# A bidirectional selective scan with gathered rows: a ring of eight pieces, products of gathered rows in steps 10 to 12, another order at the end

## The chip, the cores and the metric

The kernel runs on all 8 cores of one Trainium2 chip (trn2). The cores don't talk to each other. The metric is the device time of the slowest core, in microseconds (us). TensorE is the matrix engine, VectorE, ScalarE and GpSimd work on elements, and SyncE only issues transfers. In the profile they are PE (PEld for weight loads), DVE, ACT, POOL and SP.

## The reference

For each of 2 images, 256 channels by 4096 pixels, the pixels are put in a "spiral" order by a 4096 x 4096 permutation matrix, normalised over channels, and sent through two state-space blocks, one on the sequence and one on its reverse. The results go through two more permutation matrices and a 1x1 convolution.

```python
x1 = einsum('ij,bcj->bci', spiral_eye, x).transpose(0, 2, 1);  x2 = flip(x1, axis=1)
def mamba(u, ...):
    x, z = split(u @ in_proj, 2)                 # 256 -> 2 x 512
    x = silu(conv_b + causal 4-tap convolution of x)
    dt, B, C = split(x @ x_proj, [16, 32])
    delta = softplus(dt @ dt_w + dt_b)
    h = h * exp(delta * A) + delta * x * B       # for each time step; 512 channels x 16 states
    y = (h * C summed over states) + x * D
    return (y * silu(z)) @ out_proj
m1, m2 = mamba(layernorm(x1), ...), mamba(layernorm(x2), ...)
out = conv_w @ concat(despiral_eye @ m1, despiral_r_eye @ m2) + conv_b
```

## The kernel before

**Shares.** Four cores have one image. Each core computes both scans in full, 4096 time steps by 512 channels, and writes y to DRAM; of the output it makes its own 1024 pixels (8 tiles of 128 rows, NTO).

**Units and steps.** The sequence is cut in chunks of 512 (T). A unit is one chunk in one direction: 16 units, 0 to 7 forward and 8 to 15 backward. A unit has 16 steps (STEPS_PER_UNIT), each for 2 of the 16 states and half of the channels, that is four blocks (BLOCKS) of 128 channels x 512. So there are 256 steps g.

In one step GpSimd multiplies delta * x by two rows of B (L1267, 128x2048). ScalarE makes four exponentials into PSUM (L1132), one a block. VectorE runs four scans (L1334). The products with C are VectorE's for two or three blocks (L1340) and GpSimd's for the rest (L1198), three steps later. TensorE sums over states by adding transposes in y_ps (L809, `sum_block`, again three steps later), and the skip products (L823) start each half unit. The states of h lie in five buffers (RING), so GpSimd's product of step g waits for the sums of step g - 5 (`summed`). SyncE loads two rows of B (L658, two buffers) and two rows of C (L667, four buffers) for each step, broadcast over 128 partitions, 512 KB each. The order on VectorE in a step is: scans 0 and 1, C products 0 and 1, the step sizes of the next unit (L1313, steps 9 and 14 alone), scans 2 and 3, C product 2.

**Products in the background.** All other matmuls are "products", in one order for TensorE (`make`) and ScalarE (`take`), written out by `Plan.step`. A product goes into one of two PSUM banks (g_ps, by its place in the order modulo 2). TensorE waits until the product two before has been taken, and where that one was a "d", until VectorE has made the step sizes from its bank (`delta_ready`). MAKE says how many products TensorE makes ahead of each block's sums: up to two ahead of block 0 and nine ahead of block 2. GRAB says how many ScalarE takes behind each exponential. The products are:

- "f": a matmul with one 128-row tile of a permutation matrix finds the rows' numbers (L727). Tiles 0 to 31 are of spiral_eye, 32 to 47 of the core's share of the despiral matrices. ScalarE turns the result into indices (L897 to L909), and GpSimd gathers the rows by indirect DMA two steps later. VectorE takes moments one step after that, ScalarE normalises one step later.
- "n": the turn (transposes) of a normalised tile; four make the input of one chunk (`TURN_AT`).
- "x", "c", "proj", "d" with four blocks each (proj one): input projection, convolution, the rows dt, B and C, step sizes (steps 0 to 13 of the unit before).
- "w": folds of out_proj with conv_w, unit 0 alone.
- "a", "z", "y", "o" for output tile e: transposes of gathered normalised rows (L748), z (L753), transposes of gathered gated y (L757), output product (L761). Tiles of the forward scan are made in units 7 to 15, those of the backward one partly in unit 15 and partly behind the last step.

**The pieces.** A tile of a permutation matrix comes in four pieces of 512 KB. The first 8 tiles are loaded before the scans. The others go through a ring of EYE_RING buffers in the order `STREAM` (L596, loaded by SyncE at `RELOAD_AT`). A buffer is free when "f" has been made from it or, if the piece is also counted, when ScalarE's count of its zeros is done (L976, one piece a step); its next load is put three steps (RELOAD) behind that. For despiral tiles the counts are at find + 1 to find + 4. For unit 6 on, finds are at steps 7 and 15.

**The end.** Behind the last sums, the last y block is stored; GpSimd gathers the 8 tiles of backward y (L1302) and adds the bias to the forward results (L1306). VectorE multiplies each gathered tile by silu(z) (L1395), TensorE turns it (L853), ScalarE copies it (L1189), TensorE multiplies it (L864) into one of two banks, VectorE adds (L1400) and SyncE stores.

## Time and profile before

| what | us |
|---|---|
| median of 3 runs | 1996.18 |
| lowest, highest | 1994.24, 2000.38 |
| the profiled execution | 1998.4 |
| its span, slowest core (7) | 1996.6 |
| its span, fastest core (5) | 1975.7 |

The profile is of one execution; the span is from the first to the last instruction of a core, and all rows of the next sections are of core 7. Times are us from the start of the span. "L1267" is a line of the kernel; "<-" names what ended a wait. In the windows, PEclk is the clock that TensorE was granted, as a share of 2.4 GHz.

### The profile page before, as it was taken

Reading aid. Unit: us, or ns where it says so; the run is one execution under the profiler, and the core shown is the slowest. Engines: PE = TensorE matmul, PEld = TensorE weight load, DVE = VectorE, ACT = ScalarE, POOL = GpSimd, SP = SyncE. Lnnn points to the kernel's source line nnn. Section 1 sums busy time; section 2 is a strip of 40 time slices with the busy share of each in tenths; the row PEclk is TensorE's granted clock in tenths of the full one; section 3 lists DMA queues with packets and bytes.
Section 4 is the critical chain, followed back from the end, with each engine's and each line's share of the span. In section 5 each row is a group of like instructions: output and inputs, shape, how many; then the busy total and the mean of one; then the engine's idle time right before and its main releaser. Section 6 shows DMA issues by size and latency. Waiting matters only on the chain.

```text
span 1996.6 us, 25042 instructions; the slowest of 8 cores (1975.7 to 1996.6 us)
## 1 busy us (share of the span) xinstructions
PE 1366.6 (68%) x7554; PEld 938.9 (47%) x7554; DVE 1715.2 (86%) x1891; ACT 1447.8 (73%) x3194; POOL 1732.6 (87%) x671
## 2 busy tenths in 40 slices
PE   1766686868677786758576576867757686776665
PEld 1334555545444554435354454545444454445444
DVE  0068899999989999889898998989899998999993
ACT  3467777877868787778777786777778777786752
POOL 0078899999999999999899898899989989999993
PEclk9968896879778786978778697878868787787787
DMA  9769788998989889788888887787878888787552
GB/s 261 246 180 279 213 252 254 256 241 240 257 251 254 236 247 246 223 245 245 232 247 239 224 237 224 232 252 229 243 244 237 224 223 268 220 244 225 172 161 78
DMA packets 149888, 463.22 MB, mean 232 GB/s; under 512 B 19920, under 2 KB 41680, under 8 KB 149744
## 3 DMA queue, kind: packets, MB, share of 16 engines
q1 hardware_dynamic: 141072, 444.59, 77.4%
q0 software_dynamic: 5120, 10.52, 1.7%
q10 hardware_dynamic: 3552, 6.42, 0.9%
q8 instruction: 62, 1.02, 0.2%
q14 instruction: 82, 0.67, 0.1%
HBM read 434.20 MB, written 27.26 MB: 231 GB/s over the span
## 4 chain that ended last, share of the span: by engine, by line
POOL 35%; DMA 20%; issue 17%; PE 15%; DVE 7%; ACT 5%; SPq 1%; POOLq 0%; ACTq 0%; DVEq 0%
POOL arena L1267 22%; DMA arena<-bc_scr 14%; POOL arena L1198 8%; PE y_ps L809 5%; DMA arena<-despiral_dram 4%; DVE da_ps L1334 4%; PE g_ps L791 4%; POOL arena L1207 2%; DVE arena L1340 2%; PE g_ps L796 2%; DMA arena<-spiral_dram 2%; PE g_ps L761 1%; ACT da_ps L1132 1%; DVE arena L1334 1%; PE g_ps L775 1%
## 5 line engine op out<-in xcount | busy, mean ns | idle before, releaser
L1267 POOL TENSOR_TENSOR arena<-arena 128x2048 f32<-128x2048 f32 x256 | 1160.6, 4534 | 107.9 <-PE y_ps L809 73.7
L1334 DVE TENSOR_TENSOR_SCAN da_ps<-da_ps,arena 128x512 f32<-128x512 f32 x708 | 881.6, 1276 | 100.6 <-ACT da_ps L1132 85.9
L809 PE MATMUL y_ps<-arena 128*128 128x128 f32 x4096 | 597.1, 306 | 285.2 <-POOL arena L1198 284.8
L809 PEld LDWEIGHTS y_ps<-arena 128*128 128x128 f32 x4096 | 536.0, 159 | 400.8 <-POOL arena L1198 309.1
L1132 ACT ACTIVATE da_ps<-arena 128x512 f32<-128x512 f32 x1024 | 684.3, 684 | 17.5 <-ACT arena L914 0.5
L1340 DVE TENSOR_TENSOR arena<-da_ps,arena 128x512 f32<-128x512 f32 x708 | 455.2, 673 | 10.2 <-DMA arena<-bc_scr 10.2
L1334 DVE TENSOR_TENSOR_SCAN arena<-da_ps,arena 128x512 f32<-128x512 f32 x316 | 394.9, 1264 | 30.4 <-ACT da_ps L1132 30.3
L1198 POOL TENSOR_TENSOR arena<-arena 128x512 f32<-128x512 f32 (+1 forms) x256 | 390.1, 1524 | 3.1 <-ACT arena L999 3.1
L785 PE MATMUL g_ps<-arena 128*128 128x512 f32 x512 | 239.1, 612 | 4.6 <-ACT arena L924 4.5
L999 ACT ACTIVATE arena<-da_ps 128x2 f32<-128x2 f32 (+1 forms) x452 | 74.9, 166 | 190.7 <-DVE arena L1340 182.6
L976 ACT ACTIVATE arena<-arena 128x1024 f32<-128x1024 f32 x192 | 200.5, 1044 | 0.1
L727 PE MATMUL g_ps<-arena 128*128 128x2 bf16 x1536 | 52.9, 165 | 135.3 <-DMA arena<-despiral_dram 64.0
L785 PEld LDWEIGHTS g_ps<-arena 128*128 128x128 f32 x512 | 95.0, 195 | 105.3 <-issue 98.9
L775 PE MATMUL g_ps<-arena 128*128 128x512 f32 x256 | 131.5, 662 | 11.3 <-ACT arena L924 9.4
L1239 POOL DMA_INDIRECT arena<-x_tok_dram,rows x32 | 31.4, 980 | 104.0 <-ACT arena L905 100.5
L727 PEld LDWEIGHTS g_ps<-arena 128*128 128x128 bf16 x1536 | 50.5, 103 | 148.7 <-DMA arena<-despiral_dram 65.3
L823 PE MATMUL y_ps<-arena 128*128 128x128 f32 x512 | 91.6, 353 | 28.4 <-ACT arena L1020 28.4
L823 PEld LDWEIGHTS y_ps<-arena 128*128 128x128 f32 x512 | 86.8, 262 | 37.2 <-issue 37.0
L796 PE MATMUL g_ps<-arena 16*128 16x512 f32 x128 | 94.5, 875 | 10.6 <-ACT arena L941 7.0
L1006 ACT ACTIVATE arena<-arena 128x1 f32<-128x1 f32 (+1 forms) x256 | 49.1, 192 | 62.7 <-DVE arena L1334 62.7
L791 PE MATMUL g_ps<-arena 128*48 128x512 f32 x128 | 92.2, 887 | 0.0
L775 PEld LDWEIGHTS g_ps<-arena 128*128 128x128 f32 x256 | 52.6, 216 | 70.8 <-issue 55.5
(94 smaller groups left out, 1079.7 us busy)
## 6 DMA issues: line engine op xcount, KB each, us to landing
arena<-bc_scr SPq DMA_DIRECT2D x512, 512.0 KB, 6.6
arena<-spiral_dram SPq DMA_DIRECT2D x216, 512.0 KB, 16.6
arena<-despiral_dram SPq DMA_DIRECT2D x64, 512.0 KB
y_scr<-arena SPq DMA_DIRECT2D x32, 512.0 KB
xt_scr<-arena ACTq DMA_DIRECT2D x8, 512.0 KB, 8.5
xn_scr<-arena SPq DMA_DIRECT2D x32, 128.0 KB, 9.7
arena<-xt_scr SPq DMA_DIRECT2D x8, 512.0 KB
arena<-in_proj_dram SPq DMA_DIRECT2D x2, 512.0 KB, 15.5
```

Of the source, the lines that this page charges most:

```text
L775: m = nc.tensor.matmul(bank, lay.w_in[:, k, col:col + P], moving, start=(k == 0), stop=(k == KD - 1))
L785: m = nc.tensor.matmul(bank, lay.conv_diag[:, j, a], x_pre[:, j, a:a + T], start=(a == 0), stop=(a == TAPS - 1))
L791: m = nc.tensor.matmul(bank[0:W + DTR], lay.w_proj[:, k], xs[n % 2][:, k], start=(k == 0), stop=(k == KI - 1))
L796: m = nc.tensor.matmul(bank, lay.w_dt[W:W + DTR, j * P:(j + 1) * P], proj[W:W + DTR], start=True, stop=True)
L809: m = nc.tensor.matmul(sums_at(q, b % KH), hb[g % RING][:, b, q * P:(q + 1) * P], ident, is_transpose=True, start=False, stop=last, skip_g ...
L823: m = nc.tensor.matmul(sums_at(q, k), xs[n % 2][:, at, q * P:(q + 1) * P], lay.skip_diag[n // NCH][:, at], start=(k == 0 and q % 2 == 0), ...
L976: nc.scalar.activation(piece, piece, ACT.Exp, scale=-3e38, accum_out=lay.zeros[:, p.cell:p.cell + 1]).then_inc(counted, 1)
L1132: nc.scalar.activation(da_ps[:, b], delta(n, k), ACT.Exp, scale=a_neg[n // NCH][:, k, st:st + 1]).then_inc(da_ready, 1)
L1198: nc.gpsimd.tensor_tensor(h, h, c_bc[g % C_RING][:, T:].unsqueeze(1).to_broadcast([P, BLOCKS - first, T]), ALU.mult).then_inc(hc_pool, 1)
L1267: nc.gpsimd.tensor_tensor(hb[g % RING].rearrange("p (s k) t -> p s k t", s=2), both, rows_b, ALU.mult).then_inc(bu_ready, 1)
L1334: nc.vector.tensor_tensor_scan(h, da_ps[:, b], hb[g % RING][:, b], where[:, st, k:k + 1], ALU.mult, ALU.add).then_inc(scanned, 1)
L1340: nc.vector.tensor_tensor(hb[g % RING][:, b], da_ps[:, b], c_bc[g % C_RING][:, b // 2 * T:(b // 2 + 1) * T], ALU.mult).then_inc(hc_vector, 1)
```

## The change

- The ring of pieces has 8 buffers, not 6. The buffers for the start stay 16 in all.
- GRAB goes from (0, 0, 1, 9) to (0, 0, 0, 9): ScalarE takes products behind the fourth exponential of a step alone. The "d" products of steps 8 and 13 and the sums keep their places.
- The finds of tiles 8 to 13 go from steps 1, 3, 5, 7, 11, 15 to 1, 4, 7, 10, 12, 16, and the turns of tiles 8 to 11 from step 12 to step 15.
- For the output tiles of the forward scan: "a" from step 14 to 10, "y" from 12 to 11, "o" from 14 to 12, "z" from 15 to 12; the gather of z's rows from step 11 to 8, the gate from 11 to 10.
- The end: the bias is loaded early into memory of its own; GpSimd adds it ahead of the gathers; the last products go through four banks (two of y_ps, two of g_ps), with TensorE's wait for the last copies of y_ps put in front of all.

```diff
--- before.py
+++ after.py
@@ -40,9 +40,10 @@
 X_RING = 8
 PIECES = 4
 PIECE = NT // PIECES
-EYE_RING = 6
+EYE_RING = 8
 EARLY_TILES = 8
-EARLY_RING = EYE_RING + 10
+BUSY_TILES = EARLY_TILES + 4
+EARLY_RING = EYE_RING + 8
 C_LAG = 3
 SILU_AFTER = 5
 FLAG_UNIT = UNITS - 1
@@ -53,7 +54,7 @@
          7: [("proj", 1)], 8: [("d0", 1), ("d1", 1)], 13: [("d2", 1), ("d3", 1)]}
 MAKE = (2, 0, 9, 0)
 
-GRAB = (0, 0, 1, 9)
+GRAB = (0, 0, 0, 9)
 
 SOFT_AT = {(8, 0): (0, 0), (8, 1): (0, 1), (8, 2): (1, 0), (8, 3): (1, 1), (9, 0): (2, 0), (9, 1): (2, 1),
            (13, 0): (0, 2), (13, 1): (0, 3), (13, 2): (1, 2), (13, 3): (1, 3), (14, 0): (2, 2), (14, 1): (2, 3)}
@@ -75,8 +76,8 @@
 
 def find_steps():
 
-    at = {EARLY_TILES: 1, EARLY_TILES + 1: 3, EARLY_TILES + 2: 5, EARLY_TILES + 3: 7}
-    for i in range(EARLY_TILES + 4, NT):
+    at = {EARLY_TILES + k: step for k, step in enumerate((1, 4, 7, 10, 12, 16))}
+    for i in range(EARLY_TILES + 6, NT):
         n, slot = divmod(i - EARLY_TILES - 2, 4)
         at[i] = n * STEPS_PER_UNIT + (3, 7, 11, 15)[slot]
     for i in range(NT, NEYE):
@@ -88,10 +89,9 @@
 FIND_AT = find_steps()
 
 GATHER_LATER, MOMENTS_LATER, NORM_LATER = 2, 3, 4
-TURN_AT = {i: (i // TC - 2) * STEPS_PER_UNIT + 12 for i in range(EARLY_TILES, NT)}
-
-
-BUSY_TILES = EARLY_TILES + 4
+TURN_AT = {i: (i // TC - 2) * STEPS_PER_UNIT + (15 if i < BUSY_TILES else 12) for i in range(EARLY_TILES, NT)}
+
+
 REREAD_FROM = FIND_AT[NT - 1] + 4
 
 
@@ -162,10 +162,10 @@
 def after_scan_products():
     at = {}
     for e in range(NTO):
-        at.setdefault((NCH - 1 + e) * STEPS_PER_UNIT + 14, []).append(("a", e))
-        at.setdefault((NCH - 1 + e) * STEPS_PER_UNIT + 15, []).append(("z", e))
-        at.setdefault((NCH + e) * STEPS_PER_UNIT + 12, []).append(("y", e))
-        at.setdefault((NCH + e) * STEPS_PER_UNIT + 14, []).insert(0, ("o", e))
+        at.setdefault((NCH - 1 + e) * STEPS_PER_UNIT + 10, []).append(("a", e))
+        at.setdefault((NCH - 1 + e) * STEPS_PER_UNIT + 12, []).append(("z", e))
+        at.setdefault((NCH + e) * STEPS_PER_UNIT + 11, []).append(("y", e))
+        at.setdefault((NCH + e) * STEPS_PER_UNIT + 12, []).insert(0, ("o", e))
     for i in range(NTO):
         at.setdefault(LAST * STEPS_PER_UNIT + SECOND_FROM + i, []).append(("a", NTO + i))
         at.setdefault(LAST * STEPS_PER_UNIT + SECOND_FROM + i + 1, []).insert(0, ("z", NTO + i))
@@ -174,10 +174,10 @@
 
 POST_AT = after_scan_products()
 
-Z_ROWS_AT = {(NCH - 1 + e) * STEPS_PER_UNIT + 11 if e < NTO else LAST * STEPS_PER_UNIT + SECOND_FROM + e - NTO - 1: e
+Z_ROWS_AT = {(NCH - 1 + e) * STEPS_PER_UNIT + 8 if e < NTO else LAST * STEPS_PER_UNIT + SECOND_FROM + e - NTO - 1: e
              for e in range(OUTS)}
 Y_ROWS_AT = {(NCH + e) * STEPS_PER_UNIT + 8: e for e in range(NTO)}
-GATE_AT = {(NCH + e) * STEPS_PER_UNIT + 11: e for e in range(NTO)}
+GATE_AT = {(NCH + e) * STEPS_PER_UNIT + 10: e for e in range(NTO)}
 
 STORE_X_AT = {FIND_AT[i] + 8: i for i in range(EARLY_TILES, NT)}
 STORE_Y_LOW, STORE_Y_HIGH, LOAD_X = 15, 7, 12
@@ -264,6 +264,7 @@
         self.state = [c.take(DS * KI).rearrange("p (s k) -> p s k", s=DS) for _ in range(DIRS)]
         self.z_turned = c.take(KD * P).rearrange("p (k n) -> p k n", k=KD)
         self.z_first = c.take(DIN)
+        self.bias = c.take(DIM)
 
         late = c.take(NTO * DIM + 2 * DIN)
         self.got = late[:, 0:NTO * DIM].rearrange("p (i n) -> p i n", i=NTO)
@@ -295,7 +296,6 @@
         e = Carve(hb_words)
         self.last_rows = e.take(NTO * DIN).rearrange("p (i n) -> p i n", i=NTO)
         self.last_turned = e.take(NTO * DIN).rearrange("p (i k n) -> p i k n", i=NTO, k=KI)
-        self.bias = e.take(DIM)
         self.out_sb = self.x_in_words.rearrange("p (i n) -> p i n", i=NTO)
 
 
@@ -566,6 +566,10 @@
 
         return 2 * (i + 1) + max(0, i + 1 - NT - NTO)
 
+    def last_bank(i):
+
+        return (g_ps if i % 4 >= 2 else y_ps)[:, i % 2, 0:DIM]
+
     def from_scratch(n):
         return again or n >= NCH
 
@@ -643,6 +647,7 @@
                 load_piece(sp, j)
             for i in range(TC):
                 store_x(i)
+            sp.dma_start(lay.bias, t["bias"].to_broadcast([P, DIM])).then_inc(bias_ld, 16)
         else:
             weights.load_x(sp, t, 0)
             weights.load_projections(sp, t, 0)
@@ -688,10 +693,6 @@
             if s == LOAD_X and n + 2 < UNITS and from_scratch(n + 2):
                 load_x_in(n + 2)
         load_c(UNITS * STEPS_PER_UNIT - 1)
-        if not again:
-
-            sp.wait_ge(summed, UNITS * STEPS_PER_UNIT)
-            sp.dma_start(lay.bias, t["bias"].to_broadcast([P, DIM])).then_inc(bias_ld, 16)
         store_y(LAST, 1)
         if not again:
             for i in range(NTO):
@@ -843,6 +844,9 @@
             for b in range(BLOCKS):
                 sum_block(g, b)
         if not again:
+
+            pe.wait_ge(y_out, 2 * HALVES * UNITS)
+            pe.wait_ge(taken, len(plan.products))
             for i in range(NTO + 1):
                 if i < NTO:
 
@@ -855,13 +859,10 @@
                 if i:
                     e = i - 1
                     pe.wait_ge(last_taken, e + 1)
-                    if e >= 2:
-                        pe.wait_ge(out_ready, e - 1)
-                    else:
-
-                        pe.wait_ge(y_out, 2 * HALVES * UNITS)
+                    if e >= 4:
+                        pe.wait_ge(out_ready, e - 3)
                     for k in range(KI):
-                        m = nc.tensor.matmul(y_ps[:, e % 2, 0:DIM], lay.last_turned[:, e, k], lay.w_out[1][:, k],
+                        m = nc.tensor.matmul(last_bank(e), lay.last_turned[:, e, k], lay.w_out[1][:, k],
                                              start=(k == 0), stop=(k == KI - 1))
                     m.then_inc(last_product, 1)
 
@@ -1296,15 +1297,15 @@
         for g in range(UNITS * STEPS_PER_UNIT - C_LAG, UNITS * STEPS_PER_UNIT):
             times_c(g)
         if not again:
+            pool.wait_ge(bias_ld, 16)
+            pool.wait_ge(taken, took("o", NTO - 1))
+            nc.gpsimd.tensor_tensor(lay.got, lay.got, lay.bias.unsqueeze(1).to_broadcast([P, NTO, DIM]), ALU.add
+                                    ).then_inc(biased, 1)
             pool.wait_ge(y_st, 16 * HALVES * UNITS)
             for i in range(NTO):
                 at = NT + NTO + i
                 pool.indirect_dma_start(lay.last_rows[:, i], None, y_scr,
                                         bass.IndirectOffsetOnAxis(ap=rows[:, at:at + 1], axis=0)).then_inc(rows_got[i % X_RING], 16)
-            pool.wait_ge(bias_ld, 16)
-            pool.wait_ge(taken, took("o", NTO - 1))
-            nc.gpsimd.tensor_tensor(lay.got, lay.got, lay.bias.unsqueeze(1).to_broadcast([P, NTO, DIM]), ALU.add
-                                    ).then_inc(biased, 1)
 
     def vector_program(dve):
         def step_sizes(n, j, at):
@@ -1397,7 +1398,7 @@
             dve.wait_ge(biased, 1)
             for i in range(NTO):
                 dve.wait_ge(last_product, i + 1)
-                nc.vector.tensor_tensor(lay.out_sb[:, i], y_ps[:, i % 2, 0:DIM], lay.got[:, i], ALU.add).then_inc(out_ready, 1)
+                nc.vector.tensor_tensor(lay.out_sb[:, i], last_bank(i), lay.got[:, i], ALU.add).then_inc(out_ready, 1)
 
     return {"sync": sync_program, "tensor": tensor_program, "scalar": scalar_program, "gpsimd": gpsimd_program,
             "vector": vector_program}
```

## Rows read from the trace of the kernel before

**Rows 1.** The page's parts 1, 5 and 6: busy time, groups, DMA issues.

```profile
PE 1366.6 (68%) x7554; PEld 938.9 (47%) x7554; DVE 1715.2 (86%) x1891; ACT 1447.8 (73%) x3194; POOL 1732.6 (87%) x671
...
L809 PE MATMUL y_ps<-arena 128*128 128x128 f32 x4096 | 597.1, 306 | 285.2 <-POOL arena L1198 284.8
...
arena<-bc_scr SPq DMA_DIRECT2D x512, 512.0 KB, 6.6
```

**Rows 2.** Waits: engine, line, what ended them; us in total, times, longest.

```profile
PE y_ps L809 <- POOL arena L1198: 284.8, 88, 6.7
...
DVE da_ps L1334 <- ACT da_ps L1132: 85.9, 49, 5.8
...
PE g_ps L727 <- DMA arena<-despiral_dram: 64.0, 16, 7.8
```

**Rows 3.** Windows of units 0 and 1: length, busy (x), PEclk, DMA share.

```profile
122.47:246.97 124.50, 78.63 (x64) 0.83 0.84 251
246.97:356.78 109.81, 78.41 (x64) 0.80 0.90 254
```

**Rows 4.** Windows of steps 7 and 8, unit 2, then units 6-13.

```profile
403.58:416.58 13.00, 9.83 (x8) 0.74 1.00 274
...
sum 153.90, DVE 90.10; mean DVE 10.01
```

**Rows 5.** Timeline, unit 11, steps 5 to 8: start, length, engine [idle before].

```profile
1413.11 0.77 SPq L596 DMA_DIRECT2D arena<-despiral_dram  x1
...
1425.79 0.44 SPq L596 DMA_DIRECT2D arena<-despiral_dram  x1
...
1433.56 0.38 PE L727 MATMUL g_ps<-arena 128*128 128x2 bf16 x8 [6.30 <-DMA arena<-despiral_dram]
...
1439.24 0.59 ACT L941 ACTIVATE arena<-g_ps 48x512 f32<-48x512 f32 x1 [3.20 <-PE g_ps L791]
...
1441.30 1.29 DVE L1334 TENSOR_TENSOR_SCAN da_ps<-da_ps,arena 128x512 f32<-128x512 f32 x1 [2.14 <-ACT da_ps L1132]
```

**Rows 6.** Windows of steps 13 and 14, unit 7, then units 8-14.

```profile
1013.70:1027.90 14.20, 9.82 (x8) 0.51 0.96 270
...
sum 138.13, DVE 79.80; mean DVE 9.97
```

**Rows 7.** Timeline of unit 11, steps 11 to 15.

```profile
1466.54 1.30 ACT L1132 ACTIVATE da_ps<-arena 128x512 f32<-128x512 f32 x2
...
1469.17 2.45 DVE L1334 TENSOR_TENSOR_SCAN da_ps<-da_ps,arena 128x512 f32<-128x512 f32 x2
...
1470.12 0.58 ACT L937 ACTIVATE arena<-g_ps 128x512 f32<-128x512 f32 x1
...
1486.71 3.75 PE L761 MATMUL g_ps<-arena 128*128 128x256 f32 x8 [6.21 <-issue]
...
1490.50 0.39 ACT L939 ACTIVATE arena<-g_ps 128x256 f32<-128x256 f32 x1 [4.78 <-PE g_ps L761]
...
1493.79 1.96 PE L753 MATMUL g_ps<-arena 128*128 128x512 f32 x4
```

**Rows 8.** Windows of TensorE in step 14 of unit 11.

```profile
1486.70:1490.40 3.70, 3.69 (x9) 0.50 0.75 271
1490.60:1493.20 2.60, 2.60 (x27) 0.77 0.86 260
```

**Rows 9.** Step 12 of unit 0 as a window.

```profile
212.45:224.82 12.37, 4.92 (x4) 0.72 0.96 298
```

**Rows 10.** Timeline of the end.

```profile
1970.17 5.93 DVE L1395 TENSOR_TENSOR arena<-arena 128x512 f32<-128x512 f32 x3 [0.48 <-DMA arena<-y_scr,rows]
...
1976.58 3.61 PE L864 MATMUL y_ps<-arena 128*128 128x256 f32 x8 [3.80 <-DVE arena L1400]
...
1980.46 1.90 PE L864 MATMUL y_ps<-arena 128*128 128x256 f32 x8
```

## The prediction

> **What bounds the kernel now.** I read the page's busy times first, of the slowest core, with its span of 1996.6 us. VectorE and GpSimd are both near nine tenths busy [rows 1], so what can be won is the idle rest of VectorE, not a faster instruction. The table of waits comes second and says whose fault that rest is. Behind the start, VectorE waits above all for ScalarE's exponentials. TensorE waits 64.0 us for pieces of the despiral matrices, and 284.8 us for GpSimd, which is slack of its own [rows 2]. Third come windows cut at the first scan of each unit, which show where a unit pays. Unit 1 takes 109.81 us and is the undisturbed case; unit 0 takes 124.50, 14.7 more [rows 3]. Windows of two steps then find the places that come back in every unit. Steps 7 and 8 take 13.00 us in unit 2, so an ordinary step is 6.5; in units 6 to 13 the same pair adds up to 153.90 - 13.00 = 140.90 over eight units [rows 4]. Steps 13 and 14 take 14.20 in unit 7, and 138.13 - 14.20 = 123.93 over units 8 to 14 [rows 6]. The timeline says why, for one unit each.
>
> **Step 7, eight pieces instead of six.** In unit 11 the last piece for product "f" is issued at 1425.79. TensorE stands 6.30 us until it lands and multiplies at 1433.56. "proj" is queued behind "f" on TensorE, ScalarE waits 3.20 us for "proj" at 1439.24, and the next exponential is behind that in ScalarE's order, so VectorE loses 2.14 us at 1441.30 [rows 5]. With a ring of six, the last piece of such a row tile is loaded at step find + 1; with eight, each piece goes two steps earlier (I worked both lists out from find_steps, eye_stream and reload_steps). The piece before in that order was issued at 1413.11 [rows 5], two SyncE steps ahead; from there the 7.7 us between issue and use end at about 1421, 5 us before TensorE comes to "f" (1433.56 - 6.30 = 1427.3). The wait is gone, and "proj" and ScalarE's copies are then ready in the idle of ScalarE. Unit 2 shows that pair with an "f" whose pieces are there: 13.00. So the gain is 140.90 - 8 x 13.00 = 36.9 us. Bounds: zero if the earlier loads only trade places with other late rows; 36.9 is also the top. What hides ScalarE's six small operations for "f" is its wait for VectorE between the second and the third exponential of a step; unit 2 has that cover too. I take 36.9.
>
> **Steps 10 to 12, the gathered rows.** Now "o" is the first product of step 14. The bank it takes was read by VectorE's step sizes, so it waits until 1486.71; ScalarE, which takes products behind the third exponential, stands 4.78 us for it at 1490.50, and the fourth exponential is queued behind [rows 7]. The change empties step 14 and sends the take behind the fourth exponential. Against unit 7, where only "a" is there, the seven units lose 123.93 - 7 x 14.20 = 24.5 us [rows 6]; that goes. What comes in its place: "a" at step 10 waits for the step sizes of step 9 and "y" at step 11 for the gate, now one step earlier. Behind both on TensorE are sums and the skips, and GpSimd and ScalarE wait for those; between them TensorE now idles several us, so I cost these at nothing (0.5 us a unit if that cover is gone). Step 12 is the tight one. "o" must wait for the copy of "y", which ScalarE now makes behind the fourth exponential of step 11: 1466.54 + 1.30 + 0.58 = 1468.4, 0.75 us before the first scan of step 12 at 1469.17 [rows 7]. Count from that scan. "o" takes 3.75 and ends at 3.0. "z" takes 1.96 at full clock, 2.6 here because part of it runs at the low one: 5.6. The sixteen sums, 597.1 / 256 = 2.33 us [rows 1] or less at full clock, take 1.9: 7.5. "d2", half of "z", takes 1.0: 8.5. ScalarE's copy and the second exponential of step 13 (0.65 to 0.7 each) end at 9.9. The second scan of step 13 would start at 6.5 + 1.25 = 7.75, so VectorE stands 2.1 us per unit. Bounds: at the low clock throughout, "z" ends at 6.5, the sums at 10.1, "d2" at 12.0 and the exponential at 13.4, a stall of 5.6; with everything at full clock there is none. "o" follows a wait, and today's "o" runs at 0.50 of the clock, 1.2 GHz, and 0.77 is back some 4 us after [rows 8]. I take 2.1: seven units return 24.5 - 14.7 = 9.8 us, between 24.5 and -14.7. The gather of z's rows goes from GpSimd's step 11 to its step 8, behind a product and ahead of the gather of y's rows, and the gate from 11 to 10; each costs GpSimd the same there, and it stands idle in step 8 today.
>
> The Trainium skill, "TensorE: Matmul & The Clock Gate", section "What's actually happening", says that the array is throttled to 1.2 GHz by default and that activity releases it. By that rule the new wait ahead of "o" keeps "o" slow; the trace's 0.50 agrees. Were step 12 wholly slow by it, the sum would be the rival on step 12 below instead of the 9.8.
>
> **Unit 0.** Step 12 takes 12.37 us against 6.5, because eight products (four turns, four folds) pass through two banks [rows 9]. The turns go to step 15 and "f" for tile 12 joins the folds. Half of the eight are left there, so I leave half of the 5.9 us: 2.9 gained. The finds at 1, 4, 7, 10, 12 and 16, most with all four pieces loaded two or three steps ahead, take away a late piece at step 7 and some of ScalarE's load before the Silu of step 5. Of the other 14.7 - 5.9 = 8.8 us of unit 0 they may give half, about 4. Against that, "x0" of unit 2 must wait for four turns that end with step 15, and the busiest steps of TensorE follow: I put half a step, 3.3 us, against it. I take 3.5 us gained, between -3 and 10.
>
> **ScalarE's takes behind the fourth exponential.** The same instructions in another order. Each take ends one exponential, about 0.67 us, later, and the fourth exponential comes that much earlier. TensorE's "x2" and "c0" start 0.65 us later in each unit; what hides it is TensorE's slack against GpSimd, 284.8 us or 18 a unit [rows 2]. I cost it at nothing here; uncovered, it is the rival of the other sign.
>
> **The end.** Three of VectorE's gatings take 5.93 us because GpSimd adds the bias beside them. The third product waits 3.80 us for the first output add, behind all gatings on VectorE, and then runs slow: the fourth starts 3.88 us after it, where the pace after is 2.2 [rows 10]. The bias add moves ahead of the gathers, into GpSimd's wait for the last store, and four banks let four products go ahead. That is 3.80 + 1.7 = 5.5 us, between 3 and 7. The bias's own load goes out with the first stores, 128 KB, at nothing: SyncE is not waited for there.
>
> **Sum.** 36.9 + 9.8 + 3.5 + 5.5 = 55.7 us off the profiled execution, whose own time is 1998.4 and span 1996.6: 1942.7. The median of the runs is 2.2 below that execution, 1996.18, so 1940.5; I say 1940.
>
> **The rivals.**
> Step 12 takes over the stall of step 14. All of it runs at the low clock, 3.5 us more in seven units, 24.5: 1965. For it: the windows of steps 13 and 14 show 0.50 in "o" [rows 8]. Against it: step 12 is busy without a gap once "o" has begun.
> The pieces crowd out the rows of B and C. The 16 DMA engines are at 1.00 in unit 2's window [rows 4], and those rows land in 6.6 us at the median [rows 1], as long as a step of 6.5. If the deeper ring makes them 0.1 us later per step, 256 steps cost 26 us: 1966. Against it: the number of loads does not change, only their lead. The Trainium skill, "DMA: Bandwidth & Descriptors", section "Issuing engines are not separate DMA queues", says that all transfers run on the same 16 engines and interleave, so more in flight means each lands later; the share of 1.00 agrees.
> The pieces were not what was late. Steps 7 and 8 stay, 36.9 come back: 1977. Against it speak the releaser and the 6.30 us.
> Late takes (the other side): if two banks leave TensorE no slack, each of about ten take steps in sixteen units passes its 0.67 us on, 107 us: 2047. It decides from 52% of them passed on, 55.7 / 107. Against it: TensorE's 18 us of slack a unit.
> Nothing new is late: the stall of 2.1 does not come, unit 0 gives 10: 1940 - 14.7 - 6.5 = 1919.
>
> **How the numbers follow.** Chances: forecast 0.48, step 12 0.16, crowding 0.10, pieces not late 0.04, late takes 0.05, nothing late 0.17. I expect 1940, the likeliest case. The range 1910 to 1972 takes in forecast, step 12, crowding and nothing late, and leaves out about 2 in 10 with the tails. Within 0.3% (6 us, about what a measurement of this kernel can tell from no change) there is only a mixture of late takes and crowding: 0.03. Faster 0.92, slower 0.05.
>
> **What would show it.** Right: steps 7 and 8 near 13 us in units 6 to 13, no TensorE wait for despiral pieces; steps 13 and 14 near 16; "o" ahead of the step sizes; unit 0 near 118 to 121; no wait between the products of the end, which is then 5 us shorter. Wrong: scans that wait at step 13 for over 4 us, TensorE's "x2" to "c3" later and GpSimd waiting for sums, ordinary steps above 6.5, or rows of B and C that land after GpSimd is ready.

## The result and the profile after

The kernel after takes 1927.57 us in the median of four runs (1923.88 to 1935.59), the kernel before on the same chip 1996.89 (1994.24 to 2000.38). The ratio is 0.9657, with a 95% interval from 0.9623 to 0.9692: faster by 69 us, where 56 were forecast. That is inside the stated range, 12 us below the forecast of 1940 and 9 above the rival in which nothing new is late (1919). The profiled execution took 1928.92 us with a span of 1927.1, on core 1; all rows of the kernel after are of that core.

First the page's parts 1, 4, 5 and 6 of the kernel after, which answer to [rows 1]; every line number is one higher than before.

```profile
PE 1402.3 (73%) x7554; PEld 962.3 (50%) x7554; DVE 1708.0 (89%) x1891; ACT 1450.8 (75%) x3194; POOL 1733.8 (90%) x671
...
POOL 46%; DMA 29%; issue 13%; PE 5%; DVE 3%; ACT 2%; SPq 1%; POOLq 0%; ACTq 0%; DVEq 0%
...
L1268 POOL TENSOR_TENSOR arena<-arena 128x2048 f32<-128x2048 f32 x256 | 1160.4, 4533 | 44.4 <-issue 40.8
...
L810 PE MATMUL y_ps<-arena 128*128 128x128 f32 x4096 | 644.7, 321 | 238.1 <-POOL arena L1199 237.6
...
arena<-bc_scr SPq DMA_DIRECT2D x512, 512.0 KB, 6.4
```

GpSimd is busy for 90% of the span, and the chain that ended last runs through it for 46% (35% before). The chain's share of DMA, 29%, is mostly loads of rows of B and C (28%, and 14% before); experiment 10 gives the rows of B one buffer more. GpSimd waits 44.4 us in all ahead of its large product. The same row of before, which did not stand above, reads:

```profile
L1267 POOL TENSOR_TENSOR arena<-arena 128x2048 f32<-128x2048 f32 x256 | 1160.6, 4534 | 107.9 <-PE y_ps L809 73.7 <-issue 30.3 <-DMA arena<-bc_scr 2.7
```

So 63 us of GpSimd's idle time are gone. The waits of the kernel after (us in total, times, longest) answer to [rows 2].

```profile
PE y_ps L810 <- POOL arena L1199: 237.6, 107, 6.2
...
DVE da_ps L1335 <- ACT da_ps L1133: 45.4, 29, 4.5
...
PE g_ps L797 <- ACT arena L942: 31.0, 11, 3.6
...
DVE da_ps L1335 <- POOL arena L1268: 22.1, 24, 2.6
```

TensorE's wait for despiral pieces, 64.0 us before, does not occur any more. VectorE's wait for exponentials fell from 85.9 to 45.4 us, while its wait for GpSimd's product rose from 13.4 (15 times) to 22.1 (24 times). Its waits for rows of C are 10.9 us, and were 10.2. Windows cut as before show where the time went, of the kernel after: units 0 and 1; step 12 of unit 0; steps 7 and 8 of unit 2 and then the sum with units 6 to 13; steps 13 and 14 of unit 7 and the sum with units 8 to 14.

```profile
120.95:235.90 114.95, 78.50 (x65) 0.74 0.89 258
235.90:352.64 116.74, 78.70 (x65) 0.71 0.94 245
...
204.88:213.21 8.33, 4.92 (x4) 0.81 1.00 312
...
401.18:414.18 13.00, 9.83 (x9) 0.85 0.94 265
...
sum 118.29, DVE 88.53; mean DVE 9.84
...
993.51:1007.55 14.04, 9.84 (x8) 0.62 0.90 221
...
sum 114.61, DVE 78.26; mean DVE 9.78
```

Steps 7 and 8 of units 6 to 13 take 118.29 - 13.00 = 105.29 us, 35.6 less than in [rows 4]. Steps 13 and 14 of units 8 to 14 take 114.61 - 14.04 = 100.57, 23.4 less than in [rows 6]. Step 12 of units 8 to 14, before and then after, is the one place that grew:

```profile
1469.17:1475.67 6.50, 4.90 (x5) 0.50 0.51 124
...
sum 46.82, DVE 34.30; mean DVE 4.90
```

```profile
1096.85:1105.15 8.30, 4.91 (x4) 0.76 0.46 112
...
1424.87:1433.15 8.28, 4.91 (x4) 0.74 0.59 112
...
sum 52.27, DVE 34.49; mean DVE 4.93
```

It costs 5.5 us more. Units 0 and 1 together take 2.6 less (234.31 and 231.69), and the other steps of units 2 to 15 take 6.0 less. The first scan starts 1.5 us earlier, and the tail behind the last scan is 5.8 shorter. All of it, 35.6 + 23.4 - 5.5 + 2.6 + 6.0 + 1.5 + 5.8, is 69.4 of the 69.5 us between the two spans.

These are two different cores, 7 and 1, and cores differ: the first scan starts between 117 and 126 us in both kernels. In the mean over all eight cores the span falls by 73.3 us (1987.8 and 1914.5): 33.7 in steps 7 and 8, 24.4 in steps 13 and 14, 8.4 in units 0 and 1, 6.5 in the tail and 7.0 in the other steps, against 6.5 lost in step 12. The 1.5 us ahead of the first scan are not in the mean (120.9 and 121.0), so they are no gain.

The timeline of unit 11 in the kernel after, from step 11 to the start of step 13, says what is late in step 12.

```profile
1418.54 1.30 ACT L1133 ACTIVATE da_ps<-arena 128x512 f32<-128x512 f32 x2
1419.50 4.53 POOL L1268 TENSOR_TENSOR arena<-arena 128x2048 f32<-128x2048 f32 x1
...
1419.78 0.58 ACT L938 ACTIVATE arena<-g_ps 128x512 f32<-128x512 f32 x1
...
1420.50 1.97 PE L762 MATMUL g_ps<-arena 128*128 128x256 f32 x8 [0.25 <-ACT arena L938]
...
1422.31 1.88 PE L754 MATMUL g_ps<-arena 128*128 128x512 f32 x4
...
1423.99 2.36 POOL L1208 TENSOR_TENSOR arena<-arena 128x1024 f32<-128x1024 f32 x1
...
1426.30 2.34 POOL L1199 TENSOR_TENSOR arena<-arena 128x1024 f32<-128x1024 f32 x1
...
1428.61 4.51 POOL L1268 TENSOR_TENSOR arena<-arena 128x2048 f32<-128x2048 f32 x1
...
1433.15 2.47 DVE L1335 TENSOR_TENSOR_SCAN da_ps<-da_ps,arena 128x512 f32<-128x512 f32 x2 [1.70 <-POOL arena L1268]
```

The scan at 1433.15 starts step 13 and waits 1.70 us for GpSimd's product, which ends at 1433.12. GpSimd comes to it without a gap, from the product of step sizes (L1208, 2.36) and a C product over two blocks (L1199, 2.34 where one block takes 1.26). This is the C product of step 9, which GpSimd makes three steps later. TensorE's "o" (L762) and "z" (L754) were done at 1424.2, before step 12 began.

### The profile page after: what moved, and what is told of

Read it like the earlier page. It is cut to its first block, busy times and chain, and to the rows that moved or that the text cites. A ratio compares the mean times of both kernels' runs of the same rounds, so it can differ in the third digit from the quotient of the medians.

```text
span 1927.1 us, 25032 instructions; the slowest of 8 cores (1896.3 to 1927.1 us)
## 1 busy us (share of the span) xinstructions
PE 1402.3 (73%) x7554; PEld 962.3 (50%) x7554; DVE 1708.0 (89%) x1891; ACT 1450.8 (75%) x3194; POOL 1733.8 (90%) x671
## 4 chain that ended last, share of the span: by engine, by line
POOL 46%; DMA 29%; issue 13%; PE 5%; DVE 3%; ACT 2%; SPq 1%; POOLq 0%; ACTq 0%; DVEq 0%
POOL arena L1268 32%; DMA arena<-bc_scr 28%; POOL arena L1199 9%; POOL arena L1208 3%; PE g_ps L786 1%; DVE da_ps L1335 1%; DMA arena<-spiral_dram 1%; DVE arena L1341 1%; SPq L588 1%; POOL arena L1245 1%; POOL arena L1217 1%; PE g_ps L792 1%; PE y_ps L810 1%; PE g_ps L776 0%; PE y_ps L865 0%
## 5 line engine op out<-in xcount | busy, mean ns | idle before, releaser
L1268 POOL TENSOR_TENSOR arena<-arena 128x2048 f32<-128x2048 f32 x256 | 1160.4, 4533 | 44.4 <-issue 40.8
L1335 DVE TENSOR_TENSOR_SCAN da_ps<-da_ps,arena 128x512 f32<-128x512 f32 x708 | 883.1, 1281 | 68.6 <-ACT da_ps L1133 45.4
L810 PE MATMUL y_ps<-arena 128*128 128x128 f32 x4096 | 644.7, 321 | 238.1 <-POOL arena L1199 237.6
L810 PEld LDWEIGHTS y_ps<-arena 128*128 128x128 f32 x4096 | 574.5, 167 | 365.3 <-POOL arena L1199 268.6
L1133 ACT ACTIVATE da_ps<-arena 128x512 f32<-128x512 f32 x1024 | 674.4, 683 | 17.2 <-ACT arena L915 0.5
L1341 DVE TENSOR_TENSOR arena<-da_ps,arena 128x512 f32<-128x512 f32 x708 | 458.2, 680 | 11.2 <-DMA arena<-bc_scr 10.9
L1199 POOL TENSOR_TENSOR arena<-arena 128x512 f32<-128x512 f32 (+1 forms) x256 | 390.1, 1524 | 3.7 <-ACT arena L1000 3.7
L786 PE MATMUL g_ps<-arena 128*128 128x512 f32 x512 | 239.3, 612 | 8.5 <-ACT arena L925 7.5
L776 PE MATMUL g_ps<-arena 128*128 128x512 f32 x256 | 138.8, 693 | 22.8 <-ACT arena L925 20.9
L824 PE MATMUL y_ps<-arena 128*128 128x128 f32 x512 | 79.2, 319 | 4.6 <-ACT arena L1021 4.6
L824 PEld LDWEIGHTS y_ps<-arena 128*128 128x128 f32 x512 | 75.6, 231 | 12.0 <-issue 11.8
```

What stands on the lines that cost most here:

```text
L776: m = nc.tensor.matmul(bank, lay.w_in[:, k, col:col + P], moving, start=(k == 0), stop=(k == KD - 1))
L786: m = nc.tensor.matmul(bank, lay.conv_diag[:, j, a], x_pre[:, j, a:a + T], start=(a == 0), stop=(a == TAPS - 1))
L810: m = nc.tensor.matmul(sums_at(q, b % KH), hb[g % RING][:, b, q * P:(q + 1) * P], ident, is_transpose=True, start=False, stop=last, skip_g ...
L824: m = nc.tensor.matmul(sums_at(q, k), xs[n % 2][:, at, q * P:(q + 1) * P], lay.skip_diag[n // NCH][:, at], start=(k == 0 and q % 2 == 0), ...
L1133: nc.scalar.activation(da_ps[:, b], delta(n, k), ACT.Exp, scale=a_neg[n // NCH][:, k, st:st + 1]).then_inc(da_ready, 1)
L1199: nc.gpsimd.tensor_tensor(h, h, c_bc[g % C_RING][:, T:].unsqueeze(1).to_broadcast([P, BLOCKS - first, T]), ALU.mult).then_inc(hc_pool, 1)
```

## The experiments

Two theories of what is left in step 12 stood against each other. T is the prediction's: TensorE's chain of "y", "o" and "z" is late, and the exponentials behind it. G is what the timeline suggests: VectorE has caught up with GpSimd, and GpSimd's large product comes late where its other work piles up. G was worded after the trace of the kernel after had been read; what it says of each experiment was put down before that run. The first four runs take the parts of the change one by one, onto the kernel before. Step times in this section are means over the eight cores and units 8 to 14, from the starts of each core's first scans, in us, with the sum of all 16 steps:

| kernel | step 7 | 8 | 12 | 13 | 14 | sum |
|---|---|---|---|---|---|---|
| before | 9.17 | 7.49 | 6.59 | 6.62 | 10.97 | 115.44 |
| 1 ring alone | 6.50 | 6.51 | 7.34 | 6.63 | 11.01 | 112.45 |
| 2 moves alone | 8.53 | 7.51 | 6.53 | 5.95 | 7.81 | 110.58 |
| after | 6.50 | 6.55 | 7.52 | 6.13 | 7.97 | 108.78 |
| 5 extra block in step 10 | 6.50 | 6.58 | 6.74 | 6.40 | 7.98 | 108.54 |
| 6 "z" in step 11 | 6.50 | 6.54 | 7.32 | 6.22 | 7.94 | 108.50 |
| 8 three extra blocks | 6.50 | 6.61 | 6.59 | 5.99 | 7.90 | 108.16 |
| 9 ring of six | 8.67 | 7.47 | 6.52 | 5.93 | 7.90 | 110.61 |
| 10 seven pieces, three B rows | 6.54 | 6.57 | 7.13 | 6.12 | 8.16 | 108.51 |
| 11 two extra blocks | 6.50 | 6.52 | 6.52 | 5.98 | 7.91 | 108.05 |
| 12 three extra blocks, "z" in 11 | 6.51 | 6.61 | 6.55 | 5.94 | 7.81 | 107.94 |

**1. The ring alone, on the kernel before.**

```
-EYE_RING = 6
+EYE_RING = 8
-EARLY_RING = EYE_RING + 10
+EARLY_RING = EYE_RING + 8
```

> The kernel before with the ring of eight pieces alone. My theory: the late despiral piece of steps 7 goes and nothing takes its place, 36.9 us off, about 1960, steps 7 and 8 near 13 us in units 6 to 13. Rival (GpSimd behind): where TensorE no longer holds it up, GpSimd's own work is the bound, and only part of the 36.9 comes, 1970 to 1980, with GpSimd's idle time ahead of its product falling by what is won. Rival (crowding): 1985 and more, ordinary steps above 6.5 us.

Measured: 1962.84 us (1962.19 to 1968.53) against 1997.28 for the kernel before of these four runs; ratio 0.9845 (0.982 to 0.987), 31 us. Steps 7 and 8 are down to 6.5 each. But step 12 rises from 6.59 to 7.34 although nothing of "y", "o" and "z" was moved. Windows of step 12, units 8 to 14, of this kernel (first, fourth, sum), and the start of step 13 in unit 11:

```profile
1093.23:1101.33 8.10, 4.90 (x4) 0.58 0.54 187
...
1433.53:1440.97 7.44, 4.90 (x4) 0.50 0.23 68
...
sum 55.71, DVE 34.34; mean DVE 4.91
```

```profile
1436.43 4.51 POOL L1267 TENSOR_TENSOR arena<-arena 128x2048 f32<-128x2048 f32 x1
...
1440.97 2.47 DVE L1334 TENSOR_TENSOR_SCAN da_ps<-da_ps,arena 128x512 f32<-128x512 f32 x2 [0.86 <-POOL arena L1267]
```

The same scan waits for the same product. So the new stall belongs to the ring. In this core 9 of the 36 us that it frees in steps 7 and 8 come back in step 12 (55.71 - 46.82); in the mean over the cores it is 5.3 of 34.3. GpSimd's idle time ahead of its product fell by 36 us, to 71.6, as G said, but the time is that of the first forecast (1960) and not the 1970 to 1980 of G: the stall is real, and smaller than G had it.

**2. The moves alone, on the kernel before.**

In short, and not in the program's own words:

```
-    (NCH - 1 + e) * STEPS_PER_UNIT + 14 ("a"), + 15 ("z");  (NCH + e) * ... + 12 ("y"), + 14 ("o")
+    (NCH - 1 + e) * STEPS_PER_UNIT + 10 ("a"), + 12 ("z");  (NCH + e) * ... + 11 ("y"), + 12 ("o")
     Z_ROWS_AT: 11 -> 8, GATE_AT: 11 -> 10
```

> The kernel before with the moved products of gathered rows alone (a, z, y, o, their gathers and the gate). My theory of the prediction: the stall of step 14 goes (24.5 us) and one of 2.1 us per unit comes at step 13 through TensorE's chain: 9.8 us off, about 1987. Rival (GpSimd behind): step 12 costs about 1 us per unit through GpSimd's late product, whatever TensorE does, so 15 to 18 us come off: 1979 to 1982.

Measured: 1962.15 us (1961.57 to 1964.74), ratio 0.9833 (0.9813 to 0.9852), 33 us, more than three times the 9.8 of the prediction and above its upper bound of 24.5. Windows of steps 13 and 14 (unit 7, unit 8, sum with units 8 to 14), and TensorE and ScalarE in unit 11:

```profile
1018.57:1032.29 13.72, 9.72 (x9) 0.62 0.89 268
1131.35:1145.06 13.71, 9.71 (x8) 0.62 1.01 295
...
sum 109.73, DVE 77.68; mean DVE 9.71
```

```profile
1450.13 0.58 ACT L937 ACTIVATE arena<-g_ps 128x512 f32<-128x512 f32 x1
...
1450.85 1.97 PE L761 MATMUL g_ps<-arena 128*128 128x256 f32 x8 [1.54 <-ACT arena L937]
...
1455.68 2.46 DVE L1334 TENSOR_TENSOR_SCAN da_ps<-da_ps,arena 128x512 f32<-128x512 f32 x2
```

The two steps lose nothing any more: 109.73 - 13.72 = 96.01 us for seven units against 123.93, 27.9 less. "o" starts 4.8 us ahead of step 12's first scan (1455.68). Neither theory's forecast came. T has no stall to explain: step 12 is at 6.53 and step 13 at 5.95. G as put down for this run, about 1 us a unit in step 12 whatever TensorE does, missed as well, although GpSimd's idle time ahead of its product fell to 72.8 us, nearly as far as with the ring alone (71.6). So the total of that idle time doesn't tell whether a stall comes. The ring frees steps 7 and 8, just ahead of the step in which GpSimd has most to do, and the moves free steps behind it; that this is the difference is read from the order of the steps and was not tested apart. The rest of the 33 us is spread; step 2 is 0.70 us shorter a unit (7.54 and 6.84) and step 7 0.64, which I had not priced.

**3. The takes alone: ScalarE takes products behind the fourth exponential.**

```
-GRAB = (0, 0, 1, 9)
+GRAB = (0, 0, 0, 9)
```

> The kernel before with ScalarE's takes behind the fourth exponential alone. Prediction's price: nothing, 1996. Rival (o in step 14): the fourth exponential no longer stands behind the wait for o, so that wait lands on the next step's first exponential instead and about 1 us per unit comes back in units 8 to 14: 1985 to 1990. Rival (late takes): up to 0.67 us per take step, anything above 2003.

Measured: 1998.8 us (1991.64 to 2006.43, 10 runs), ratio 1.0003 (0.998 to 1.0025). By itself it does nothing that ten runs can tell, as priced.

**4. The end alone** (bias add ahead of the gathers, four banks for the last products; all else as before).

> The kernel before with the new end alone (early bias, bias add ahead of the gathers, four banks). Prediction's price: 5.5 us off, 1991, the stretch behind the last scan 5.5 us shorter and all else unchanged. Rival: the last products wait for the gatings instead, under 3 us off.

Measured: 1990.99 us (1987.84 to 2011.38, 10 runs), 6 us less by the medians; the ratio is 0.9984 (0.9959 to 1.001), and its interval takes in no change at all. The traces are clearer: from the last scan to the end it takes 39.8 us in the mean over the cores (38.2 to 43.5), and 45.5 before (43.9 to 46.9). What the earlier add and what the four banks give was not run apart.

**5. GpSimd's extra block one step later, on the kernel after.** For four steps of a unit (1, 5, 9, 13) GpSimd takes two blocks of the C product and VectorE two; for the others one and three. GpSimd makes them three steps later, so its second block of step 9 falls into step 12, and that of step 10 into step 13.

```
-    ... (1, 4, 7, 10, 13) if n < NCH else (1, 5, 9, 13)
+    ... (1, 4, 7, 10, 13) if n < NCH else (1, 5, 10, 13)
```

> The kernel after, but in units 8 to 15 GpSimd takes the second block of the C product in step 10 of a unit instead of step 9 (steps 1, 5, 10, 13 for 1, 5, 9, 13); nothing of TensorE's own order is changed. What the trace of the kernel after shows in units 8 to 14: step 12 lasts 7.5 us where the kernel before had 6.6, and GpSimd's large product for that step ends just when VectorE wants it, behind a two-block C product and the product of step times. Theory G (GpSimd is late there): the extra block falls behind the product for step 12, step 12 goes back to 6.5, and the time drops by up to 1.0 us in each of 8 units, to 1920; if the stall only moves on with the block to step 13 or 14, the time stays within 3 us and the 1 us is found there. Theory T (TensorE's chain of y, o and z of the output rows is late there): nothing moves, step 12 stays at 7.5, 1927.5.

Measured: 1928.6 us (1922.44 to 1934.2), ratio 0.9636 (0.9606 to 0.9665) to the kernel before, here 2000.8 us. Step 12 falls from 7.52 to 6.74 with nothing of TensorE's order changed, which T excludes; 0.27 comes back in step 13, and in steps 9 and 10 VectorE's block has only changed places. A unit gains 0.24, less than the medians can tell: the stall has moved on with the block, as G's second branch says.

**6. "z" one step earlier, on the kernel after.**

```
-        (NCH - 1 + e) * STEPS_PER_UNIT + 12 ... ("z", e)
+        (NCH - 1 + e) * STEPS_PER_UNIT + 11 ... ("z", e)
```

> The kernel after, but the z products of an output tile are issued in step 11 instead of 12, so that only the o product is left at step 12. Theory T (the prediction's: o and z together hold up the sums and the exponentials of the next step): the 1 us that steps 12 and 13 lose in each of units 8 to 14 goes, about 7 us, 1920. Theory G (GpSimd is late in step 12, TensorE is not): step 12 stays at 7.5 and the time within 2 us of 1927.5, or a little above if z at step 11 crowds that step.

Measured: 1925.25 us (1919.43 to 1927.85), ratio 0.9628 (0.9612 to 0.9644). Step 12 stays at 7.32 and step 13 at 6.22. T wanted 6.5. The time doesn't tell it from the kernel after.

**7. The old start, on the kernel after** (finds at steps 1, 3, 5, 7, turns at step 12).

> The kernel after, but with the finds of the first new tiles at steps 1, 3, 5, 7 of unit 0 and the turns of those tiles at step 12 as in the kernel before. It prices the new start alone, which the prediction put at 3.5 us with bounds of -3 and 10, where the traces of before and after differ by 11.4 us in unit 0 less 3.0 in unit 1. If the start is worth what the traces show: 1936 (+8.4). If the longer ring and the new end of the first scans brought it and the start as predicted: 1931 (+3.5).

Measured: 1934.01 us (1929.78 to 1938.22), ratio 0.9668 (0.9645 to 0.9691) against 0.9657: 2 us by the ratios, 6 by the medians. By the mean over the cores, units 0 and 1 take 230.6 us with the old start and 226.6 with the new, 4.0 less, near the prediction's 3.5. The kernels of experiments 5, 6, 8, 11 and 12, which have the same start and ring, lie between 224.5 and 228.6, so the 4.0 are good to some 2 us. The ring had a share in these units as well, which the prediction had not priced: with the ring alone (experiment 1) they take 231.4 against 234.9 before.

**8. GpSimd takes a second block in three steps only, on the kernel after.**

```
-    ... (1, 4, 7, 10, 13) if n < NCH else (1, 5, 9, 13)
+    ... (1, 4, 7, 10, 13) if n < NCH else (1, 5, 13)
```

> The kernel after, but in units 8 to 15 GpSimd takes a second block of the C product in three steps of a unit (1, 5, 13) and not four: VectorE takes the block of step 9, one more product of 0.6 us in a unit, and GpSimd has 1.1 us less to do. Theory G (GpSimd is what sets these units by now, and step 12's 1 us is its debt): the stall of 1.0 in step 12 goes and 0.6 comes back on VectorE, 0.4 less in each of 8 units, 1924. Theory T (VectorE sets the unit, with TensorE's chain late in step 12): only the 0.6 comes in each of 8 units, 1932.

Measured: 1918.99 us (1917.74 to 1927.16), ratio 0.9604 (0.9577 to 0.963). Windows of step 12 (units 8 and 11, sum over units 8 to 14), and VectorE's wait for GpSimd in this kernel:

```profile
1094.88:1101.37 6.49, 4.91 (x4) 1.00 0.82 207
...
1419.59:1426.40 6.81, 4.91 (x5) 0.88 0.80 223
...
sum 46.38, DVE 34.35; mean DVE 4.91
```

```profile
DVE da_ps L1335 <- POOL arena L1268: 14.2, 21, 2.2
```

Step 12 is back at 6.59, its 5.5 us are gone (46.38, and 46.82 before), and VectorE pays 0.59 in step 9 (7.24 to 7.83). The unit is shorter by 0.62, where G said 0.4 and T said 0.6 longer. Units 8 to 15, where the edit is, take 864.5 us in the mean over the cores and 870.2 in the kernel after: 5.7 less. The medians have 9 and the ratios 11, but the intervals of the ratios overlap. More work for VectorE made these units shorter, as it does where GpSimd is what comes late.

**9. A ring of six in the kernel after.**

> The kernel after with the ring of six buffers of before (moves, start, gate and end as after). The ring alone took 34 us off the kernel before, mostly in steps 7 and 8, and in the same trace step 12 of units 8 to 14 rose from 6.6 to 7.3 us. Theory G (the ring lets VectorE catch up with GpSimd, which then is late in step 12): without the ring steps 7 and 8 are near 8.5 and 7.5 again, step 12 is back at 6.5, and the ring is worth about 24 in the full change against 34 alone: 1952. Theory T (the moved products bring step 12's stall): step 12 stays at 7.5 with six buffers, and the time is that of all parts less the ring, 1960.

Measured: 1960.75 us (1956.31 to 1971.11), ratio 0.9785 (0.974 to 0.983); the kernel before takes 2005.6 on this chip, so by the ratio it is 1954 of the first chip's microseconds. Steps 7 and 8 are back at 8.67 and 7.47, and step 12 at 6.52, with all moves in place. Windows of steps 7 and 8 of this kernel (unit 6 and the sum with unit 2), and of step 12 (sum over units 8 to 14):

```profile
852.11:867.41 15.30, 10.00 (x8) 0.87 0.73 211
...
sum 150.86, DVE 89.74; mean DVE 9.97
```

```profile
sum 45.53, DVE 34.32; mean DVE 4.90
```

With the moves and without the deeper ring there is no stall in step 12, with the ring and without the moves there is one, and experiments 5 and 8 take it away by moving one block of GpSimd's work. That settles whose stall it is. The ring is worth 0.0128 of the time here, 26 us, against 31 alone; the intervals don't tell these apart.

**10. Seven buffers for pieces and three for B rows.**

> The kernel after with seven buffers for pieces and three for B rows, instead of eight and two. If the eighth buffer does nothing that seven don't, and GpSimd's short waits ahead of its large product (0.9 us in step 8 of each of units 8 to 14, some 3 us in all a unit with the issues) are for the B rows, 1915 to 1922. If the waits are none of the rows', and seven buffers hold the pieces as well as eight: 1927.5. If the eighth buffer matters: steps 7 and 8 rise towards 9.2 and 7.5, up to 1938.

Measured: 1923.74 us (1920.55 to 1927.79), ratio 0.9591 (0.9557 to 0.9625), the kernel before at 2005.6. Steps 7 and 8 are as with eight pieces (6.54 and 6.57), so seven are enough. GpSimd's waits for rows of B were 1.8 us in all in the kernel after and are gone here, and step 12 stands at 7.13, so waits for these rows are not what makes most of the stall. The unit is shorter by 0.27 only, 2 us in seven units, while the ratio says 13 less. Experiments 9 to 12 share seven runs of the kernel before, from 1999.7 to 2010.8, and an error in their median moves all four ratios together; what the third B buffer gives beyond the 2 us stays open.

**11. GpSimd takes a second block in two steps only (1 and 13).**

> The kernel after, but in units 8 to 15 GpSimd takes a second block of the C product in only two steps of a unit (1 and 13). With three such steps the time was about 8 us shorter than with four, step 12 back at 6.6, and the time of a unit down by 0.6. If that was all of GpSimd's debt, the second block that is given to VectorE buys nothing and costs its 0.6 us in each of 8 units: 1924. If GpSimd still sets the units, it is worth as much again: 1911.

Measured: 1921.98 us (1916.9 to 1924.52), ratio 0.9578 (0.9544 to 0.9612). Hardly a second gain: step 12 is at 6.52, near experiment 8's 6.59, and the unit at 108.05 against 108.16. Units 8 to 15 take 862.1 us, 2.4 less than in experiment 8, and 1.6 of these are in unit 15. Nor is there a price: step 5 is 8.43 against 8.41, as it isn't set by the number of VectorE's products. In units 8 to 14 one block was enough.

**12. Experiments 6 and 8 together.**

> Both of the edits that did not lengthen the kernel after, taken together: z products in step 11, and GpSimd's second block in three steps (1, 5, 13). Alone the first gave 1925.3 and the second 1919.0. If the gain of the first was nothing: 1919. If it adds: 1917.

Measured: 1923.49 us (1922.11 to 1929.33), ratio 0.9599 (0.9565 to 0.9632), the kernel before at 2005.6: as experiment 8. Experiments 8, 11 and 12 lie below the kernel after by 0.005 to 0.008 of the time, and experiment 11's interval lies below that of the kernel after altogether; but so far below lies experiment 10 too (0.9591), whose unit is only 0.27 shorter, so for size the traces are the better measure: units 8 to 15 are shorter by 5.7, 8.1 and 7.5 us in the three. Among themselves the runs don't rank them.

The parts add up. Taken from the ratios, the ring alone gives 31.0 us, the moves 33.4, the takes -0.6, the end 3.2 and the new start 2.2 (experiment 7), 69.2 together, where the whole change gives 69; each has an interval of several us.

## Why the prediction was right, and where it was wrong

**Steps 7 and 8: right.** 36.9 us were priced, 35.6 measured between the profiled cores and 33.7 in the mean. The wait for pieces was the cause, as the ring alone and the ring of six show. (The margin of 5 us that the prediction gives the earlier piece is 6.4 by its own rows, 1413.11 + 7.77 against 1427.26; nothing hangs on it.) Not priced was what the gain would uncover: TensorE's slack against GpSimd was read, GpSimd's own against VectorE was not. Its 107.9 us of idle ahead of the large product were all there was. The whole change leaves 44.4, and where GpSimd's work is densest VectorE stands, 5.5 us in step 12 (6.5 in the mean).

**Steps 10 to 12: wrong, by the term of the new stall.** "Step 12 is the tight one" and "VectorE stands 2.1 us per unit", 14.7 in seven, did not come by the way described, and steps 13 and 14 take 14.4 us where "near 16" was to be the sign. The step that failed is the place of the copy of "y". I put it behind the exponentials at 1466.54 [rows 7], 0.75 us before step 12's first scan. But ScalarE runs ahead of VectorE, and those exponentials belong to step 12. The fourth of step 11 is in the pair before it, in the timeline of the kernel before:

```profile
1462.99 1.30 ACT L1132 ACTIVATE da_ps<-arena 128x512 f32<-128x512 f32 x2
```

1462.99 + 1.30 + 0.58 = 1464.9 is 4.3 us before the scan at 1469.17. In the kernel after the copy starts 5.1 us before it (1419.78 and 1424.87). By the prediction's own sum this alone takes the stall away: 3.55 us earlier, its chain ends 6.4 us behind the scan and not 9.9, ahead of the 7.75 at which VectorE wants it. The second error was the clock. "o" took 3.75 us behind an idle of 6.21 [rows 7], at 0.50 [rows 8]; moved, it stands behind an idle of 0.25 and takes 1.97. TensorE in the kernel before, up to "o", and then in the kernel after, step 11 of unit 11, in "o" and in "z":

```profile
1472.00:1486.70 14.70, 8.49 (x26) 0.50 0.82 267
...
1420.50:1422.45 1.95, 1.95 (x9) 1.00 1.00 349
1422.45:1424.15 1.70, 1.70 (x7) 1.00 1.07 395
```

1.00 is 2.4 GHz, where 0.50 was 1.2 GHz. The 0.50 of the old "o" was not made by the wait right ahead of it: the clock was down already in the 14.70 us before, and what stands ahead of those is an idle of 6.71 us, in which TensorE waited for GpSimd's C product (until 1471.21). The Trainium skill, "TensorE: Matmul & The Clock Gate", section "What's actually happening", has the slow clock as the default and activity as what lifts it. By that rule I argued that a wait would keep "o" slow; the trace agrees with the rule (0.50 behind the idle of 6.71, 1.00 behind work), and my use of it fell with the place of "o", since the engine was at work until just before it (3.35 of the 5.40 us ahead of it, at 1.00). With both mended "o" and "z" end ahead of the scan and there is no stall: steps 13 and 14 give 23.4 us, close to the 24.5 that the prediction had as its gain ahead of the stall. So the rival "nothing new is late" was nearer than the forecast, on this term and in the total, and the net of 9.8 was undersized by 14; 5.5 of it go back through GpSimd, by a mechanism that I had among neither the steps nor the rivals.

**Unit 0: the size right, for the start.** 3.5 were priced; experiment 7 has 4.0 in the traces, and the ring adds some 4 that were not priced. Units 0 and 1 give 8.4 us in the mean over the cores: unit 0 is 11.4 shorter and unit 1 3.0 longer, since part of the gain was work handed to the next unit. Between the profiled cores it is 2.6, because core 1 has the longest unit 1 of all (116.74, where the mean is 112.9). Unit 0 came out at 114.95, lower than the 118 to 121 expected. Step 12 of unit 0 fell from 12.37 [rows 9] to 8.33, more than the half of its excess that was priced; with the old start it is at 12.1 again.

**Takes behind the fourth exponential: right**, nothing within some 5 us (experiment 3, on the kernel before alone). The rival of the other sign, 107 us, is out.

**The end: right in mechanism, and in size within a microsecond.** 5.5 were priced, 5.8 measured between the profiled cores, 6.5 in the mean. The end of the kernel after:

```profile
1890.61 4.52 POOL L1302 TENSOR_TENSOR arena<-arena 128x2048 f32<-128x2048 f32 x1
...
1904.75 0.69 DVE L1396 TENSOR_TENSOR arena<-arena 128x512 f32<-128x512 f32 x1 [0.78 <-DMA arena<-y_scr,rows]
...
1906.71 1.90 PE L865 MATMUL y_ps<-arena 128*128 128x256 f32 x8
...
1908.88 1.90 PE L865 MATMUL g_ps<-arena 128*128 128x256 f32 x8
```

Each gating takes 0.69 us, and the third product follows the second after 2.2 us instead of waiting 3.80.

**The other rivals.** Crowding is out: rows of B and C land in 6.4 us (6.6 before), although more pieces are on their way at a time, and ordinary steps stay at 6.50. That more in flight lets each land later, as the prediction argued, does not show at this depth. "Pieces not late" is out by experiment 1. "Step 12 wholly slow" is out; its place was right and its engine wrong.

The sum was short by 69.5 - 55.7 = 13.8 us: 13.6 in steps 13 and 14 (23.4 and 9.8), 6.0 in other steps and 1.5 ahead of the first scan, which no term had, and 0.3 at the end; against them 5.5 for GpSimd in step 12, 1.3 in steps 7 and 8, and 0.9 in units 0 and 1. So the total is as near as it is partly by luck: 21.4 us of terms too small stand against 7.7 of terms too large, and the mechanism of step 12 was another one.

## What to carry to other kernels

When waits of the busiest engine are taken away, look at the idle time of every engine that feeds it, not only of the one that was late: GpSimd's 108 us of idle shrank to 44 with a gain of 69, and a place where its work piles up became the next stall. The total is not enough to tell: two parts of the change left 72 and 73 us, and only the one that freed steps just ahead of that place brought a stall. Then a few operations given back to the engine that just gained the room can be worth more than another reordering (one block a unit gave 5.7 us over eight units in the traces; moving "z" or that block, nothing that could be measured). And in an engine that runs ahead, find out which step an instruction belongs to by counting its instances, not by what it stands beside in time: one pair of exponentials off made a stall of 14.7 us out of none.

## What the runs showed of the hardware

The three gatings that took 5.93 us [rows 10] lay beside GpSimd's bias add, in the kernel before. The add and the first of the three:

```profile
1969.81 4.53 POOL L1306 TENSOR_TENSOR arena<-arena 128x2048 f32<-128x2048 f32 x1
...
1970.17 4.73 DVE L1395 TENSOR_TENSOR arena<-arena 128x512 f32<-128x512 f32 x1 [0.48 <-DMA arena<-y_scr,rows]
```

The first gating takes 4.73 us, where one takes 0.69 elsewhere, and the two behind it take 0.68 each. It ends at 1974.90, 0.56 us behind the add's end at 1974.34, and these 0.56 us are the same on all eight cores, whether the gating is recorded as starting 0.1 us ahead of the add or up to 1.0 us behind its start: it stood until the add was over, and was not slowed in proportion. VectorE's scans, which read one operand from PSUM, take 1.27 us in the mean both where they lie wholly beside GpSimd's large product (478 of them) and where they lie apart from it (209). The Trainium skill, "SBUF — State Buffer", section "Who interferes with whom", says that the port pair which VectorE and GpSimd share is an exclusive lock, that a VectorE instruction with two SBUF inputs contends with a GpSimd instruction that reads SBUF, and that one with at most one SBUF input, outside the 2-port modes, doesn't; the trace agrees in both (4.73 us for 0.69, and 1.27 us either way).
